# Relational pass of a four-layer graph network: leftovers kept in DRAM and read back instead of gathered twice

### What is the reference?

```
h = jnp.maximum(_layernorm(x, axis=-1), 0.0)
h_stack = jnp.einsum('ni,rdi->rnd', h, W)                 # 8 relations
h_src = h_stack[edge_type, src].reshape(-1, 4, 64)
h_dst = h_stack[edge_type, dst].reshape(-1, 4, 64)
attn = leaky_relu(sum(h_src * a_src) + sum(h_dst * a_dst), 0.2)
attn = softmax(attn, axis=0)                              # over the edges
out = segment_sum((h_src * attn[:, :, None]).reshape(-1, 256), dst)
x = x + out
```

### Which lines change?

The gathers of the 75 extra chunks are gone. The main gathers now fetch the true row also for edges that are left over (the marker BIG is taken out of their index instead of sending them to NOBODY). The first 75 gathered chunks, which hold those rows, are stored to a new tensor `kept_dram` by SyncE, and each extra chunk is read back from there as 128 rows in a row, beginning where its leftovers start. As rows of other chunks now come along, a mask of 0 or -1e30 for every edge is added to the logits, one more VectorE operation for each group of 12 chunks. 72 semaphores are new (36 for stores, 36 for reads), `meta2` is loaded six chunks a turn earlier.

```diff
--- before.py
+++ after.py
@@ -256,6 +256,7 @@
     msg_d = dram("msg_dram", (KEPT * U * P, D))
     attT_d = dram("attT_dram", (A32, NC1, P))
     rel_d = dram("rel_dram", (R8 * NP + P, RW))
+    kept_d = dram("kept_dram", (KD * P, RW))
     feat_d = dram("feat_dram", (NP, D + 2 * NH))
 
     with top:
@@ -1521,6 +1522,8 @@
                 LG = sb(ctx, "LG", [P, NU, NH])
                 row_at = T * D + UR * RW
                 row = arena[:, row_at:row_at + NU]
+                mask_at = meta2_at + NC2 * REC2
+                mask = arena[:, mask_at:mask_at + NU]
 
                 with ExitStack() as pctx:
                     scratch = arena[:, R8 * DH * D:2 * R8 * DH * D]
@@ -1607,18 +1610,22 @@
 
                             front, back = late_meta[:, :, 0:FRONT, :], late_meta[:, :, FRONT:U, :]
                             step = Chain(dve, sem("chain"))
-                            mask = row[:, NC1:NU].rearrange("p (t j) -> p t j", j=BACK)
-                            over = LG[:, 0:KD, 0].rearrange("p (t j) -> p t j", j=BACK)
-                            v.tensor_scalar(idx[:, 1, 0:SEAM * U], meta[:, 0:SEAM * U, 2], float(NOBODY), None, ALU.min)
-                            v.tensor_scalar(idx[:, 1, SEAM * U:NC1].rearrange("p (t s) -> p t s", s=FRONT), front[:, :, :, 2], float(NOBODY), None, ALU.min)
-                            v.tensor_scalar(over, back[:, :, :, 2], -float(BIG + NOBODY), None, ALU.add)
-                            step(v.tensor_scalar(mask, back[:, :, :, 0], 0.0, None, ALU.is_ge))
-                            step(v.scalar_tensor_tensor(mask, back[:, :, :, 0], float(P), mask, ALU.is_lt, ALU.mult))
-                            step(v.tensor_tensor(over, over, mask, ALU.mult))
-                            v.tensor_scalar(idx[:, 1, NC1:NU].rearrange("p (t j) -> p t j", j=BACK), over, float(NOBODY), None, ALU.add)
+                            over, valid = LG[:, :, 0], LG[:, :, 1]
+                            late_over, late_valid = (of[:, SEAM * U:NU].rearrange("p (t s) -> p t s", s=U) for of in (over, valid))
+                            v.tensor_copy(idx[0:1, 0, 0:KD], starts)
+                            v.tensor_scalar(over, meta[:, :, 2], float(BIG), -float(BIG), ALU.is_ge, ALU.mult)
+                            step(v.tensor_scalar(valid, meta[:, :, 0], 0.0, None, ALU.is_ge))
+                            step(v.scalar_tensor_tensor(valid, meta[:, :, 0], float(P), valid, ALU.is_lt, ALU.mult))
+                            v.tensor_tensor(over, over, meta[:, :, 2], ALU.add)
+                            step(v.tensor_scalar(valid, valid, -NEG, NEG, ALU.mult, ALU.add))
+                            v.tensor_copy(idx[:, 1, 0:SEAM * U], over[:, 0:SEAM * U])
+                            v.tensor_copy(idx[:, 1, SEAM * U:NC1].rearrange("p (t s) -> p t s", s=FRONT), late_over[:, :, 0:FRONT])
+                            v.tensor_copy(mask[:, 0:SEAM * U], valid[:, 0:SEAM * U])
+                            v.tensor_copy(mask[:, SEAM * U:NC1].rearrange("p (t s) -> p t s", s=FRONT), late_valid[:, :, 0:FRONT])
+                            v.tensor_copy(mask[:, NC1:NU].rearrange("p (t j) -> p t j", j=BACK), late_valid[:, :, FRONT:U])
                             v.tensor_copy(row[:, 0:SEAM * U], meta[:, 0:SEAM * U, 0])
                             v.tensor_copy(row[:, SEAM * U:NC1].rearrange("p (t s) -> p t s", s=FRONT), front[:, :, :, 0])
-                            v.tensor_copy(mask, back[:, :, :, 0])
+                            v.tensor_copy(row[:, NC1:NU].rearrange("p (t j) -> p t j", j=BACK), back[:, :, :, 0])
                             units = bmap[0:1, 1, SEAM * U:NU].rearrange("p (t s) -> p t s", s=U)
                             v.tensor_copy(bmap[0:1, 0, 0:SEAM * U], bmap[0:1, 1, 0:SEAM * U])
                             v.tensor_copy(bmap[0:1, 0, SEAM * U:NC1].rearrange("p (t s) -> p t s", s=FRONT), units[:, :, 0:FRONT])
@@ -1697,16 +1704,39 @@
                     with nc.Block() as block:
                         @block.gpsimd
                         def _(pool):
-                            gather_rows(pool, (0, NU), rel_d, 1, G, "msg")
+                            for n in range(NC1):
+                                s = n % UR
+                                if n >= UR:
+                                    pool.wait_ge(sem("msg"), upto(n - UR))
+                                    if n - UR < KD:
+                                        pool.wait_ge(sem(f"g_out{s}"), n // UR * 16)
+                                pool.indirect_dma_start(G[:, s, :], None, rel_d, bass.IndirectOffsetOnAxis(
+                                    ap=idx[:, 1, n:n + 1], axis=0)).then_inc(sem(f"sw_g{s}"), 16)
 
                         @block.sync
                         def _(sp):
+
+                            for n in range(KD):
+                                s = n % UR
+                                sp.wait_ge(sem(f"sw_g{s}"), gathered[s] + (n // UR + 1) * 16)
+                                sp.dma_start(kept_d[n * P:(n + 1) * P, :], G[:, s, :]).then_inc(sem(f"g_out{s}"), 16)
                             PART = NC2 // GR
                             rows = rec2_d[0:NC2 * P, :].rearrange("(j p) w -> p j w", p=P)
                             with nc.sync.Fori(0, GR) as i:
 
-                                sp.wait_ge(sem("msg"), upto(i * UR))
+                                sp.wait_ge(sem("msg"), upto(i * (UR - 6)))
                                 sp.dma_start(meta2[:, ds(i * PART, PART), :], rows[:, ds(i * PART, PART), :]).then_inc(sem("meta2_in"), 16)
+                            for s in range(UR):
+                                sp.wait_ge(sem(f"g_out{s}"), -(-(KD - s) // UR) * 16)
+                            for k in range(KD):
+                                if k % BACK == 0:
+                                    _, at = nc.values_load_multi_w_load_instructions(
+                                        idx[0:1, 0, k:k + BACK], engines=[mybir.EngineType.SP], min_val=0, max_val=(KD - 1) * P,
+                                        skip_runtime_bounds_check_because="starts are sums of the leftovers of the buckets before, under a chunk each")
+                                n = NC1 + k
+
+                                sp.wait_ge(sem("msg"), upto(n - UR))
+                                sp.dma_start(G[:, n % UR, :], kept_d[ds(at[k % BACK], P), :]).then_inc(sem(f"x_in{n % UR}"), 16)
                             sp.wait_ge(sem("meta2_in"), GR * 16)
 
                         @block.tensor
@@ -1768,7 +1798,10 @@
                                     i, (g, q, _) = c5[1], group(c5)
                                     act.wait_ge(sem("summed"), upto(g - PARTS))
                                     for j in range(q * GR, (q + 1) * GR):
-                                        act.wait_ge(sem(f"sw_g{j}"), gathered[j] + (i + 1) * 16)
+                                        if isinstance(i, int) and i * UR + j >= NC1:
+                                            act.wait_ge(sem(f"x_in{j}"), (i * UR + j - NC1) // UR * 16 + 16)
+                                        else:
+                                            act.wait_ge(sem(f"sw_g{j}"), gathered[j] + (i + 1) * 16)
                                     nc.scalar.copy(picked[:, q, :, :, R8], G[:, q * GR:(q + 1) * GR, D:RW]).then_inc(sem("ga"), 1)
                                 if ends_group(c12):
                                     g, q, chunks = group(c12)
@@ -1781,7 +1814,7 @@
                         @block.vector
                         def _(dve):
                             v = nc.vector
-                            credit(dve, "picked", "summed", "leaky", "most", "diag", "total", "high", "fall", "shifted",
+                            credit(dve, "picked", "summed", "masked", "leaky", "most", "diag", "total", "high", "fall", "shifted",
                                    "msg", "rescaled", "under", "acc")
                             v.memset(accr, 0.0)
                             v.memset(high[:, 0, :], NEG)
@@ -1865,9 +1898,12 @@
                                     dve.wait_ge(sem("ga"), upto(g))
                                     dve.wait_ge(sem("picked"), upto(g))
                                     v.tensor_reduce(logit[:, q, :, :], picked[:, q, :, :, :], AX.X, ALU.add).then_inc(sem("summed"), 1)
+                                    dve.wait_ge(sem("summed"), upto(g))
+                                    v.tensor_tensor(logit[:, q, :, :], logit[:, q, :, :], mask[:, chunks].unsqueeze(2).to_broadcast([P, GR, NH]),
+                                                    ALU.add).then_inc(sem("masked"), 1)
                                 if ends_group(c7):
                                     g, q, chunks = group(c7)
-                                    dve.wait_ge(sem("summed"), upto(g))
+                                    dve.wait_ge(sem("masked"), upto(g))
```

(2 more changed lines are left out.)

### Where does the old version spend its time?

One profiled execution on the slowest core, in us unless ns is written; L12 is line 12 of the kernel. 1 busy time (PEld: TensorE's weight loads), 2 busy tenths in 40 slices (PEclk: granted clock), 3 DMA queues, 4 the chain that ended last, 5 costly groups with the idle time before them and its releaser, 6 DMA issues. The chain is left out here.

```text
span 5037.4 us, 110198 instructions
## 1 busy us (share of the span) xinstructions
PE 3982.4 (79%) x22662; PEld 3265.6 (65%) x22663; DVE 3403.1 (68%) x9196; ACT 1788.5 (36%) x5526; POOL 3195.2 (63%) x3524
## 2 busy tenths in 40 slices
PE   6688888488987889878898566775968878568886
PEld 3466666377876778767787455664856667356665
DVE  7677777476765778667786666865237677756566
ACT  0444444121122333323332100002237667357774
POOL 0255555477766777667776677765677777247775
PEclk9799999799998999999999777897978888777777
DMA  1233333675543645345452487841454445234445
GB/s 44 89 108 108 108 107 108 121 192 139 160 112 94 192 133 157 100 125 173 139 159 64 147 271 210 248 149 55 145 109 107 104 102 106 52 101 109 108 109 99
DMA packets 633882, 637.83 MB, mean 127 GB/s; under 512 B 314926, under 2 KB 537460, under 8 KB 633716
## 3 DMA queue, kind: packets, MB, share of 16 engines
q0 software_dynamic: 149568, 384.54, 28.0%
q1 hardware_dynamic: 386164, 197.34, 14.3%
q10 hardware_dynamic: 97984, 54.35, 3.5%
HBM read 468.18 MB, written 166.84 MB: 126 GB/s over the span
## 5 line engine op out<-in xcount | busy, mean ns | idle before, releaser
L971 POOL DMA_INDIRECT G<-h_dram,idx x1572 | 1520.6, 967 | 535.9 <-issue 347.0
L1146 PEld LDWEIGHTS ps_a<-hotm,msg 128*128 128x128 f32 x4716 | 684.3, 193 | 202.0 <-DVE arena L1235 68.2
L1134 PE MATMUL ps_e<-nnw,attT 128*128 128x256 f32 x2358 | 735.3, 395 | 98.4 <-DVE prodm L1228 44.1
L1146 PE MATMUL ps_a<-hotm,msg 128*128 128x128 f32 x4716 | 727.3, 282 | 95.1 <-DVE arena L1235 92.6
L1235 DVE TENSOR_TENSOR arena<-ps_a,arena 128x256 f32 x1404 | 586.9, 418 | 213.1 <-issue 105.5
L766 POOL DMA_INDIRECT rec_dram<-rec,pos x392 | 377.5, 963 | 521.6 <-ACT rec L630 455.0
L971 POOL DMA_INDIRECT G<-feat_dram,idx x420 | 404.2, 962 | 268.1 <-POOLq L242 140.5
L1181 ACT ACTIVATE msg<-prodm 128x256 f32<-128x256 f32 x786 | 327.5, 417 | 669.5 <-DVE prodm L1228 605.2
L971 POOL DMA_INDIRECT arena<-rel_dram,idx x468 | 455.7, 974 | 156.9 <-issue 97.3
L788 POOL DMA_INDIRECT rec_dram<-now,to x396 | 390.9, 987 | 186.1 <-POOL to L785 103.4
L1134 PEld LDWEIGHTS ps_e<-nnw,attT 128*128 128x128 f32 x2358 | 367.0, 196 | 137.3 <-DVE prodm L1228 65.8
(11 more groups left out here) (349 smaller groups left out, 7980.3 us busy)
## 6 DMA issues: line engine op xcount, KB each, us to landing
gate<-rec_dram SPq DMA_DIRECT2D x126, 384.0 KB
G<-msg_dram SPq DMA_DIRECT2D x300, 128.0 KB
msg_dram<-msg ACTq DMA_DIRECT2D x270, 128.0 KB
rel_dram<-stage SPq DMA_DIRECT2D x25, 1040.0 KB
G<-h_dram,idx POOLq DMA_INDIRECT x1572
msg_dram<-arena ACTq DMA_DIRECT2D x90, 128.0 KB
at<-edge_attr SPq DMA_DIRECT2D x98, 112.0 KB
attT<-attT_dram SPq DMA_DIRECT2D x74, 144.0 KB
```

The source lines that it names most:

```text
L971: pool.indirect_dma_start(G[:, n % width, :], None, table, bass.IndirectOffsetOnAxis(ap=idx[:, which, n:n + 1], axis=0)).then_inc(sem(f"sw ...
L1134: t.matmul(ps_e[s % BANKS][:], attT[:, s // HU, s % HU, :], nnw[:], start=True, stop=True).then_inc(sem("ew"), 1)
L1146: last = t.matmul(ps_a[s % BANKS][:, h, :], of[:, h * P:(h + 1) * P], hot[:, s, :], start=True, stop=True)
```

### How long did it take before?

| | |
|---|---|
| median of 3 runs | 5044.4 us (5039.22 to 5051.12) |
| the profiled execution's own time | 5039.26 us |
| its span in the trace | 5037.4 us |
| PE / DVE / ACT / POOL busy | 79% / 68% / 36% / 63% |
| relational gathers, mean and count | 974 ns, 468 |
| granted TensorE clock, whole span | 0.888 |

### Faster or slower?

Change in run time: +0.41%.

| | before | changed |
|---|---|---|
| median, 8 runs each | 5045.05 us (5039.22 to 5051.12) | 5066.43 us (5058.85 to 5070.16) |
| ratio, 95% interval | | 1.0041 (1.0030 to 1.0052) |
| profiled execution, time and span | 5039.26, 5037.4 us | 5060.48, 5058.2 us |
| relational gathers | 468 | 393 |

What follows compares the result with a forecast made beforehand. POOL's gathers, 1.298 us each, were taken to pace the relational pass, with PE, ACT and DVE close behind. Terms -7 + 5 + 2 + 3 = +3 us gave 5047 us; range 5030 to 5064.

Steps and rivals of the forecast that it cites:

- Mask in the main chunks, +5 us: Relational pass, 33 earlier groups: one small DVE operation each, about 0.3 us with its wait, counted half: 5 us more.
- POOL paces only just: Relational pass, 33 earlier groups: POOL's gathers barely set the pace, so only half the added DVE operation counts, 5 us.
- near full: Relational pass: PE was itself taken as near full, with DVE's wait ahead of its reduce-and-add mostly on PE.
- 75 gathers fewer, -7 us: End of the relational pass, last six groups of 12 chunks: 1.0 to 1.5 us gained each without gathers, 7 us.
- The sentence of the prediction that allowed for it: The 13.12 us group around the last gather already has fewer new chunks in work, so 1.0 to 1.5 us each.
- Mask in the leftover chunks, +2 us: Last six groups of the relational pass: the added DVE operation counts in full, 2 us more.
- Clearing 72 semaphores, +3 us: Behind the relational pass: the 72 new semaphores must be cleared, estimated at 3 us more.
- Longer preparation of indices, 0: Start of the projection: longer index and mask preparation on DVE costs 0, as PE paces and DVE catches up.

### Why was the prediction wrong?

The forecast was +3 us, no measurable difference, with a range up to 5064 us. Measured were 5066.43 us, 1.0041 of the kernel before (1.0030 to 1.0052).

**The main cause** is the mask operation on VectorE, one for each group of 12 chunks. The changed kernel without it took 1.0002 of the kernel before (0.9992 to 1.0012), and the kernel before with it alone 1.0041 (1.0027 to 1.0055). In the traces the main chunks (the 393 filled first) take 559.97 us, and 15.8 less when it is taken out. The cost begins with the distance that the operation opens in VectorE's order: in the loop the accumulator add behind the reduce starts 1.02 us after it, against 0.52 us without the operation. Over 27 groups in the middle of the pass it cost 0.66 to 0.70 us a group, more than these 0.50; TensorE's mean granted clock was 0.82 there, against 0.84 to 0.85, and what of the rest the clock explains stays open.

The prediction's terms one by one:

- *Mask in the main chunks, +5 us.* This is the step that failed. It priced the operation at 0.3 us, its 0.20 us and a short wait, and took half of that because "POOL paces only just". The distance is 0.30 us in the unrolled turns, but 0.50 us in the loop, where most groups run. The operation needs the reduce's output, and with it the overlap ends in which the next VectorE operation starts before the reduce is done. Nor was there anything to halve, as GpSimd did not pace. In the kernel before it made 329 gathers while the other engines worked through 324 chunks in those 27 groups, and the profile has no wait there of any engine for a gather to land. The 1.298 us for each gather were the pace of the whole loop. GpSimd was close, though: of the 44.2 us that the profile puts down to waits for VectorE's messages in 440 us, most is the 0.30 us that lies between any two gathers, and only 10.8 us in the 27 groups go beyond that. In the changed kernel it is 26.0 us. Nor was TensorE near full, as the prediction also had it: it was busy for 352.1 of the 440 us. The same mask copied by ScalarE, 274 ns a group, cost nothing that shows: main chunks 542.69 us and the kernel at 0.9994 (0.9984 to 1.0003).
- *75 gathers fewer, -7 us.* About nothing came. The chunks of leftovers at the end took 87.56 and 88.59 us in two kernels with neither gathers nor the mask operation, and 85.10, 88.62 and 89.27 us in three kernels with the gathers. The 15.3 us that GpSimd needs for 12 gathers looked like the pace since a group took 15.4 and 15.0 us; without gathers groups take 15.6, 15.4, 14.0, 13.1 and 13.2 us. The 13.12 us around the last gather, read as what a group takes without gathers, come back to the hundredth at the same place in a kernel that has none there: it is the pass running empty. The sentence of the prediction that allowed for it allowed too little.
- *Mask in the leftover chunks, +2 us.* 0.6 us (88.12 against 87.56), 1.3 in the kernel before with the operation added (89.93 against 88.62); neither is told from scatter.
- *Clearing 72 semaphores, +3 us.* The mechanism was right, the size half of it: 5.48 us, the same to a hundredth when 72 semaphores that nobody uses were added to the kernel before.
- *Longer preparation of indices, 0.* The stage from the start of the layer to the start of the pass took 276.73 to 277.04 us in three kernels with the old or nearly the old preparation and 278.05 to 278.55 in three with the new, but also 278.08 in the one with idle semaphores. About 1 us, then, not told from scatter.
- *Not foreseen: true rows, -6 us.* A leftover edge of a main chunk now reads its own row and not the one shared row NOBODY. That alone took 6.3 us from the main chunks and brought the kernel to 0.9990 (0.9980 to 0.9999). The text of the change said it, and the prediction does not price it.

Put together by the traces: +1.4 before the pass, -6.3 by true rows, +15.8 by the mask, +1.6 that no run singles out (the stores or scatter), -0.5 in the leftover chunks, +5.5 by the clearing: 17.4 us. Each of these is a difference of two executions, and main chunks of like kernels differ by up to 4 us. The remaining 3 to 4 us to the measured 21 are within what single executions differ by.

The Trainium skill ("VectorE: DVE Perf Modes", "Rules for kernel authors") advises for chained VectorE operations to "Minimize op *count*, not sems". The first half agrees with these traces: one operation less was worth 15.8 us in the main chunks. The second half no run tests, as none has the same dependent operation with and without its semaphore. Behind the same reduce an independent operation started after 0.52 us and the one that waited for its result after 0.73 us in the loop and 0.63 us outside of it, so about half of that gap goes with the loop.

### What carries over to other kernels?

Price an added operation by the start-to-start distance that it opens between its neighbours on the engine, in the loop and outside of it, with the overlap that its dependence ends, and not by its own duration. Ask of an engine that seems to pace whether the others ever wait for what it makes: here none waited for a gather, and 75 gathers fewer gave nothing, although GpSimd's own rate was within 4% of the loop's. The same work may be free on another engine. Lanes of a gather that need no row can be costly if they all read the same one; here other rows in their place took 6 us off the start of the pass (spreading them on purpose was not tried). Count new semaphores where a block's end clears them.

### What did the runs show of the hardware?

- At the start of the pass, where the leftover edges among the 128 rows of an indirect gather all read one DRAM row, the gathers landed after 9.5 us (median; 15.0 and 14.3 us in two more kernels) against 3.1 us with true rows (3.8 and 3.9 us in three more). In one stretch of 10 us the DMA engines moved 80 GB/s while 86% busy, against 107 GB/s at 39%. From 3765 to 3850 us both had a median of 2.8 us.
- 72 more semaphores to clear on GpSimd between two blocks took 5.48 us, 76 ns each, all of it idle time on VectorE.
- A VectorE operation that needs the result of a 0.59 us reduce started 0.73 to 0.75 us after the reduce's start in a loop, with a 57 ns register operation of its own, and 0.62 to 0.64 us after it in unrolled code; one that needs no result of the reduce started 0.51 to 0.53 us after it in both (behind all but the first two reduces of the pass).
